# Gathers of a group's rows held back to four groups ahead, and the last layer's scatters put between them

**Trace summary.** How to read it: one execution, slowest core, us unless ns; L and a number is a source line. 1 busy time by engine, 2 the same in 40 slices (tenths; PEclk the granted TensorE clock), 3 DMA queues, 4 the chain that set the end, 5 groups by cost and what they waited for, 6 DMA issues and landing times.

```text
span 740.7 us, 17666 instructions
## 1 busy us (share of the span) xinstructions
PE 624.1 (84%) x7070; PEld 385.4 (52%) x7070; DVE 473.4 (64%) x1276; ACT 298.1 (40%) x505; POOL 212.7 (29%) x282
## 2 busy tenths in 40 slices
PE   6689992489999988988997696989889989899893
PEld 3255562278455653555665353466547557466352
DVE  5467758685578668855546864455477675775872
ACT  3123332011434426144441563344248467466362
POOL 6413022120510014432102744310161160340653
PEclk9799997599999879999997888899999999999997
DMA  7930007000600000000001115300232141141220
GB/s 153 292 125 2 2 16 241 10 16 7 225 2 2 2 0 1 1 0 2 2 2 30 29 31 162 109 2 2 58 82 67 33 108 53 44 97 52 58 49 12
DMA packets 44361, 40.41 MB, mean 55 GB/s; under 512 B 12043, under 2 KB 35759, under 8 KB 44152
## 3 DMA queue, kind: packets, MB, share of 16 engines
q1 hardware_dynamic: 39368, 29.87, 13.0%
q0 software_dynamic: 3584, 8.76, 5.1%
q10 hardware_dynamic: 1328, 0.66, 0.3%
HBM read 30.71 MB, written 8.81 MB: 53 GB/s over the span
## 4 chain that ended last, share of the span: by engine, by line
PE 48%; DVE 18%; issue 16%; POOL 6%; ACT 6%; DMA 5%; DVEq 0%; POOLq 0%; ACTq 0%
PE psum L588 7%; PE psum L598 6%; ACT scr L359 3%; PE psum L532 3%; PE psum L564 3%; PE psum L1830 3%; DMA scr<-y_d,rowi 2%; PE psum L1854 2%; PE psum L793 2%; PE psum L659 2%; DVE Mp L455 2%; PE psum L1840 2%; POOL scr L1566 2%; PE psum L633 2%; PE psum L647 2%
## 5 line engine op out<-in xcount | busy, mean ns | idle before, releaser
L359 ACT ACTIVATE scr<-psum 128x1024 f32<-128x1024 f32 x64 | 65.5, 1024 | 98.2 <-PE psum L598 62.8
L1444 ACT ACTIVATE b1r<-big 128x512 f32 x160 | 87.5, 620 | 36.2 <-DVE be L1617 30.4
L588 PE MATMUL psum<-scr 32*128 32x256 f32 x512 | 89.9, 437 | 11.3 <-ACT scr L359 4.6
L455 DVE TENSOR_REDUCE Mp<-psum 128x8 f32<-128x1024 f32 x64 | 77.5, 1223 | 32.6 <-PE psum L588 15.7
L598 PE MATMUL psum<-Qa,scr 32*128 32x128 f32 x1024 | 93.5, 301 | 1.2 <-ACT scr L359 0.4
L532 PE MATMUL psum<-fill,identb 128*128 128x512 bf16 x291 | 77.7, 408 | 0.2
L598 PEld LDWEIGHTS psum<-Qa,scr 32*128 32x128 f32 x1024 | 68.5, 189 | 5.7 <-ACT scr L359 1.8
L335 POOL TENSOR_TENSOR scr<-KT,hmask 128x256 f32<-128x256 f32 x64 | 38.1, 612 | 112.6 <-PE psum L598 71.3
L588 PEld LDWEIGHTS psum<-scr 32*128 32x128 f32 x512 | 39.0, 188 | 44.8 <-issue 27.6
L1754 DVE COPY scr<-psum 128x512 f32<-128x512 f32 x48 | 33.2, 691 | 40.5 <-PE psum L1840 40.2
L1840 PEld LDWEIGHTS psum<-ident,scr 128*128 128x128 f32 x232 | 24.6, 142 | 50.0 <-issue 26.3
(11 more groups left out here) (408 smaller groups left out, 1255.0 us busy)
## 6 DMA issues: line engine op xcount, KB each, us to landing
y_d<-scr SPq DMA_DIRECT2D x36, 130.0 KB
big<-in_L_ffn_W SPq DMA_DIRECT2D x2, 2048.0 KB, 9.0
big<-in_L_ffn_W SPq DMA_DIRECT2D x8, 512.0 KB, 8.8
big<-in_L_ffn_W SPq DMA_DIRECT2D x1, 4096.0 KB, 13.8
b1r<-in_L_ffn_b SPq DMA_DIRECT2D x1, 2048.0 KB, 9.8
scr<-y_d,rowi POOLq DMA_INDIRECT x36, 3.3
scr<-in_ctx SPq DMA_DIRECT2D x1, 512.0 KB, 5.0
x<-in_x ACTq DMA_DIRECT2D x1, 512.0 KB, 5.8
```

The lines of the kernel that those rows point to most:

```text
L359: act.activation(PT[i % 2][:, c, :], pair(WU), ACT.Exp, scale=SCALE).then_inc(S(f"exp{c}"), 1)
L455: dve.tensor_reduce(Mp[:, HC * c:HC * c + HC, DH:DH + 1], pair(2 * c).rearrange("p (j k) -> p j k", j=HC), AX.X, ALU.max, negate=True).the ...
L588: ins = pe.matmul(bank[2 * c + s // 2][:, 2 * P * n:2 * P * n + 2 * P], QT[rows, c, i, :], Km[rows, i % KB, c, :, :].rearrange("p v k -> p ...
L1444: ins = act.activation(W2d[d % len(W2d)][:, F * u:F * u + F], W2[k.layer][:, bass.ds(e * F, F)], ACT.Copy)
```

**Old kernel.**

| | before |
|---|---|
| median of 3 runs | 744.49 us |
| the profiled execution's own time | 742.48 us |
| its span in the trace | 740.7 us |
| TensorE (PE) busy | 624.1 us, 84% |
| VectorE (DVE) busy | 473.4 us, 64% |
| ScalarE (ACT) busy | 298.1 us, 40% |
| GpSimd (POOL) busy | 212.7 us, 29% |
| mean granted clock of TensorE | 0.934 |

**Computes.**

```python
def _unipool_layer(xt, router, W1, W2):
    probs = jax.nn.softmax(xt @ router, axis=-1)
    w = jnp.max(probs, axis=-1)
    idx = jnp.argmax(probs, axis=-1)

    def body(acc, params):
        w1, w2, i = params
        h = jax.nn.silu(xt @ w1) @ w2
        sel = jnp.where(idx == i, w, 0.0)
        return (acc + sel[:, None] * h, None)
    out, _ = jax.lax.scan(body, jnp.zeros_like(xt), (W1, W2, jnp.arange(W1.shape[0])))
    return out
# four layers, the same W1 and W2, a router each; then
x = x + _L3_ffn_ref(_layernorm(x, axis=-1), L3_ffn_routers, L3_ffn_W1, L3_ffn_W2)
```

**Change tried.** A gather waits until group g-4, not g-8, is turned, in all four layers. In the last layer the scatter of group g-5 follows the gather of group g from g = 5 on, each scatter with its own conversion of 128 tokens' numbers in place of one for all, and the last five scatters come behind the gathers. The marking of the pads in layers 0 to 2 stays as it was.

```diff
--- before.py
+++ after.py
@@ -1561,11 +1561,19 @@
 
             def gather(g):
                 q = ORDER[g]
-                if g >= XG:
-                    pool.wait_ge(S("xsT_ps"), chain_group(li, g - XG) + 1)
+                if g >= 4:
+                    pool.wait_ge(S("xsT_ps"), chain_group(li, g - 4) + 1)
                 pool.indirect_dma_start(rows[:, g, :], None, rows_from[li][:, :],
                                         bass.IndirectOffsetOnAxis(rowi[:, q:q + 1], 0)
                                         ).then_inc(S(f"rows_in{g % XG}"), 16)
+
+            def scatter(g):
+                pool.wait_ge(S(f"rows_in{g % XG}"), rows_in(li, g))
+                link(pool, pool.tensor_copy(tok[:, g:g + 1], rows[:, g, 2 * D:2 * D + 1]))
+                pool.wait_ge(S("y_ready"), chain_group(li, g) + 1)
+                pool.indirect_dma_start(out.rearrange("b p d -> (b p) d"), bass.IndirectOffsetOnAxis(tok[:, g:g + 1], 0),
+                                        rows[:, g, 0:D], None, bounds_check=B * P - 1, oob_is_err=False
+                                        ).then_inc(S("rows_out"), 16)
 
             for g in range(NG):
                 if g == 2:
@@ -1574,21 +1582,18 @@
                                        w3[:, 0:nt, :].unsqueeze(2).to_broadcast([P, nt, NG, 3]), ALU.mult
                                        ).then_inc(S("wg_ready"), 1)
                 gather(g)
+                if li == NT - 1 and g >= 5:
+                    scatter(g - 5)
+            if li == NT - 1:
+                for g in range(NG - 5, NG):
+                    scatter(g)
+                return
             for g in range(NG - XG, NG):
                 pool.wait_ge(S(f"rows_in{g % XG}"), rows_in(li, g))
-            if li < NT - 1:
-                link(pool, pool.tensor_scalar(padded[:, :], rows[:, :, 2 * D], PAD_ID - 0.5, 100.0, ALU.is_ge, ALU.mult))
-                pool.tensor_tensor(erevn, erev[:, :].unsqueeze(1).to_broadcast([P, NG, E16]),
-                                   padded[:, :].unsqueeze(2).to_broadcast([P, NG, E16]), ALU.add
-                                   ).then_inc(S("pads_marked"), 1)
-                return
-            link(pool, pool.tensor_copy(tok[:, :], rows[:, :, 2 * D]))
-            tokens_out = out.rearrange("b p d -> (b p) d")
-            for g in range(NG):
-                pool.wait_ge(S("y_ready"), chain_group(li, g) + 1)
-                pool.indirect_dma_start(tokens_out, bass.IndirectOffsetOnAxis(tok[:, g:g + 1], 0),
-                                        rows[:, g, 0:D], None, bounds_check=B * P - 1, oob_is_err=False
-                                        ).then_inc(S("rows_out"), 16)
+            link(pool, pool.tensor_scalar(padded[:, :], rows[:, :, 2 * D], PAD_ID - 0.5, 100.0, ALU.is_ge, ALU.mult))
+            pool.tensor_tensor(erevn, erev[:, :].unsqueeze(1).to_broadcast([P, NG, E16]),
+                               padded[:, :].unsqueeze(2).to_broadcast([P, NG, E16]), ALU.add
+                               ).then_inc(S("pads_marked"), 1)
 
         def dve_slots(dve, link, nt, E, rank, totals):
```

**Outcome.** Run time went up by 1.2%.

| | before | after |
|---|---|---|
| median of 10 runs each | 745.45 us | 755.58 us |
| lowest to highest | 741.39 to 750.06 | 750.23 to 758.91 |
| ratio, 95% interval | | 1.0125 (1.0081 to 1.0169) |
| the profiled execution's own time | 742.48 us | 750.41 us |
| its span in the trace | 740.7 us | 748.7 us |

The account below looks back on a forecast made before the run. TensorE and the two engines feeding it were taken to set the order. Lost lead of 0 to 0.5 us and a 0.6 us tail summed to +0.5 to +1 us; forecast 745.3 us, range 741 to 750.

Parts of the forecast that it names:

- when TensorE wants group 6: Last layer: TensorE wants group 6's rows at about 712.1 us; they land at 710.8, so it holds by 1.2 us.
- My 0.87 us from a sum to its scatter: Last layer: a scatter starts 0.87 us after VectorE's sum, as read before the change, putting scatter 0 at 706.2 us.
- the start of group 11's gather: Last layer's clock: group 11's gather starts at about 714.7 us, some 8 us later, still before the next layer's expert choice.
- such a loop of 7.2 us: Slower way: a loaded DMA of 4.6 us per gather makes the two-step loop 7.2 us, costing 1 to 2 us; slower by over 1%: 0.05.
- The tail: Last layer's end: each of the last two scatters has its token copy ahead, 0.2 us and a wait, 0.6 us together.
- Pairs of gather and scatter: Last layer, GpSimd: about 2.8 us a pair against 2.68; lead shrinks 0.1 a group over five groups, costing 0 to 0.5 us.
- The wait on group g-4: First three chain layers: gathers waiting for group g-4, 10.7 us ahead of use, only give back unused lead.
- the sooner start of the early scatters: Last layer's end: it gains nothing, since the last three scatters run back to back, sums coming faster than scatters start.
- The gain that I had allowed for: Each layer's first rows land sooner; a third less of TensorE's 7.3 us waits gives about 742 us; faster by over 1%: 0.03.

**Why the prediction was wrong.**

I forecast 745.3 us, 741 to 750, no change that matters; the change costs 1.25%.

**The main cause.** GpSimd works its instructions off in order. In the last layer the gather of group 6 now stands behind a scatter that waits for a sum of VectorE, and its rows land 1.8 us after TensorE wants to turn (transpose) them. The same comes again at groups 9 and 11: TensorE waits 1.72, 1.70 and 1.33 us, and from the turning of group 5 to the last sum it is 30.7 us instead of 23.8. These are the sums of group 0, first before, then after (timeline of VectorE):

```profile
705.03 0.34 DVE L1758 SCALAR_TENSOR_TENSOR scr<-psum,wslot,scr 128x128 f32<-128x128 f32 x1
```

```profile
704.68 0.34 DVE L1763 SCALAR_TENSOR_TENSOR scr<-psum,wslot,scr 128x128 f32<-128x128 f32 x1
```

From the end of this sum (705.02 us in the trace after) to the landing of group 6's rows it takes 5.85 us: 0.93 to the scatter's start, 1.33 to the gather's start, 3.59 to the landing at 710.87. TensorE wants those rows 4.0 us after the sum (709.38 - 705.37 in the trace before). With the alternation alone, gathers waiting on group g-8 as before, the kernel took 754.13 us, ratio 1.0111, and with the scatters two groups further back (g-7 instead of g-5), the rest unchanged, 745.63 us, ratio 1.0017. So the distance between sum and gather decides, not the alternation as such. Nor do the scatters slow the gathers' transfers: in the last layer these landed 2.8 to 4.6 us after their start before (median 3.8), and 2.8 to 3.6 after (median 3.2).

The Trainium skill's page "DMA: Bandwidth & Descriptors", section "Anatomy of one DMA — SWDGE (gpsimd) path", says that any semaphore wait of a DMA happens on the issuing sequencer before the dispatch. The trace agrees: GpSimd stood for 6.37 us ahead of the first scatter, and the gather behind it started 1.33 us after the scatter had.

**The step that failed: when TensorE wants group 6.** The prediction took the turning at 704.02 us for that of group 3, and so put group 6 three steps later, at 712.1, with 1.2 us to spare. Counting from the start of the layer in the trace before (timeline of TensorE, the same instruction from the last layer's first on) gives:

```profile
693.87 0.33 PE L1863 MATMUL psum<-ident,scr 128*128 128x128 f32 x1 [0.51 <-DMA scr<-y_d,rowi]
...
695.58 0.33 PE L1863 MATMUL psum<-ident,scr 128*128 128x128 f32 x1
...
698.18 0.27 PE L1863 MATMUL psum<-ident,scr 128*128 128x128 f32 x1
...
700.86 0.27 PE L1863 MATMUL psum<-ident,scr 128*128 128x128 f32 x1
...
709.38 0.27 PE L1863 MATMUL psum<-ident,scr 128*128 128x128 f32 x1
...
712.01 0.27 PE L1863 MATMUL psum<-ident,scr 128*128 128x128 f32 x1
```

The first four are groups 0, 1, 2 and 3; 704.02 is group 4, 706.70 group 5, 709.38 group 6 and 712.01 group 7. The instructions of GpSimd and their order were right: I had scatter 0 at 706.2, gather 6 at 707.6 and its rows at 710.8, and the trace has 705.95, 707.28 and 710.87. That the last of the three agrees to 0.1 us is in part luck: the layer was 0.35 us ahead after, and the landing took 3.59 us where I had put the median of all chain layers, 3.2. My 0.87 us from a sum to its scatter was also misread: the first scatter before waited for GpSimd's conversion, which ended at 710.65, while its sum had been done since 705.37. Scatters that did wait for a sum started 0.79 to 0.80 us after it before, and scatter 0 after the change 0.93, so this moved little. Set against 709.4 instead of 712.1, the same sum gives a wait of 1.4 us in place of 1.2 us to spare. The same miscount put the start of group 11's gather, which now waits for the turning of group 7, at 714.7; that turning is at 712.01.

**What a late group does next was priced too low.** VectorE's sums stand behind its copies of the turned rows, so a late group delays the sum, the scatter, and the gather behind it: it is a loop over two groups. From the turning of group 7 (715.16) to the landing of group 9's rows (722.34) it takes 7.18 us, where two steps of TensorE take 5.4. The steps from turning to turning, after against before, lose 1.9 us at group 6, 1.6 at 7, 0 at 8, 1.9 at 9, 0 at 10 and 1.5 at 11, 6.9 us in all. As a way to a slower kernel I had named such a loop of 7.2 us, but only if each gather took 4.6 us to land, and 1 to 2 us for it: the loop was right, the condition and the size were not, as a landing of 3.6 us was enough.

**The clock.** 1.6 us of the 6.9 are the step from group 6 to group 7, which takes 4.25 us against 2.63, with the granted clock at 0.50 (1.2 GHz) from 712 to 715 us and falling to it within 1.1 us of the end of the first wait, of 1.72 us. In the three kernels with such a first wait (1.72 us with the whole change, 1.83 with the conversions moved to VectorE, 1.95 with the alternation alone) this step took 4.1 to 4.25 us; in the five without it, the kernel before among them, it took 2.63. The Trainium skill's page "TensorE: Matmul & The Clock Gate", section "Loop structure matters more than you think", shows a loop with a long DMA wait between every matmul as one in which TensorE goes cold, that is, to its lower clock. The trace agrees at that first wait only: behind the later waits of 1.70 and 1.33 us the clock stays at 1.00, and no run here shows why.

**The tail: mechanism right, size too small.** I had put 0.3 us on each of the last two scatters for the conversion ahead of it, 0.6 us. It is 0.7 each: they start every 1.97 us instead of 1.28, because the conversion of 0.20 us is followed by 0.80 until the scatter starts, where a scatter right behind another starts 0.30 us after that one's end. From the last sum to the last scatter it is 3.2 us against 1.7. With VectorE converting, the order unchanged, it is 1.8 us again.

**Pairs of gather and scatter.** I had 2.8 us a pair; it is 3.4 (from gather 6 at 707.28 to gather 7 at 710.69), for the same reason: the scatter between them starts 0.84 us after its conversion. With the scatter of g-5 behind the gather of g, as in the change, this did not matter: moving the conversion off GpSimd left the stretch from group 5 to the last sum at 31.0 us, against 30.7 after and 23.8 before. One group further back (g-6) it is all that matters: 26.2 us with GpSimd converting and 750.03 us in all, 23.8 us with VectorE converting and 744.15 us.

**What held.** The wait on group g-4 costs nothing that shows: alone it gives 745.98 us, ratio 1.0007, and group 11's gather still starts 10.1 us ahead of its use. That the sooner start of the early scatters gains nothing at the end held too, as the last scatters follow the last sums. The gain that I had allowed for did not come: the gathers of the last three chain layers landed a median of 2.9 us after their start instead of 3.3, but up to the last layer the waits of TensorE, its weight loads included, for these rows were 4.8 us in all after and 4.9 before.

**The account.** 6.9 us of waits and lower clock and 1.5 us of tail, less 0.35 us by which the layer was ahead at group 5 (706.35 against 706.70), are the 8.0 us between the spans of the two traces. The timed runs say 9.3 us (1.25% of 745.45), with 6.0 to 12.6 in the interval. Both traces are of executions near the lower end of their kernel's runs; nothing says where the rest lies, if it is there.

**What to carry to other kernels.**

Before a prefetch is put behind another instruction on an in-order engine, add up the path from what that instruction waits for to the landing of the prefetched data, and set it against the time at which the same trace uses them. Name each repeated instruction by counting from the first of its stage: a lead of two steps or of three was the whole difference here. Where the path is too long, moving the waiting instruction back by a step can gain more than making it faster: here the time from the turning of group 5 to the last sum fell from 30.7 us to 26.2 by one group more between sum and gather, and not at all by taking the conversion off GpSimd. Both together brought it back to 23.8, so a small conversion between two DMA issues was best left to an engine that had time.

**What was not expected of the hardware.**

- A scatter (an indirect DMA) of GpSimd that had to wait starts 0.8 to 0.95 us after the wait's end: 0.79 us behind a sum of VectorE before (718.72 to 719.51), 0.84 behind GpSimd's own conversion after. Right behind another indirect DMA it starts after 0.30. So a conversion of 0.20 us makes each scatter 0.7 us dearer. A gather is also an indirect DMA, and it does not pay this: with the wait on g-4 alone, group 11's waited 1.68 us for TensorE's turning of group 7, which ended at 717.44, and started 0.28 us later. No run here shows what makes the difference.
- The first wait of TensorE for rows behind the turning of group 5, of 1.7 to 1.95 us, was followed, within about 1 us, by some 3 us at the lower clock in three kernels of three; a second and a third wait of 1.3 to 1.9 us in the same layer were not. A fall does not need such a wait: in the kernel with one group more between sum and gather and GpSimd converting, the clock also fell from 698 to 701 us, behind a wait of 0.63 us, where the same instructions ran at 1.00 before.
